# A graph layer's scatter-add: two accumulation tables in HBM in place of three

### What does this kernel compute?

```python
# N_NODES = 6250, IN_CH = OUT_CH = 128, EDGE_DIM = 32
def _L0_gnn_ref(x, row, col, norm, edge_attr, W, b):
    msg_x = norm[:, None] * x[col]
    agg = jax.ops.segment_sum(msg_x, row, num_segments=N_NODES)
    msg_e = norm[:, None] * edge_attr
    agg_e = jax.ops.segment_sum(msg_e, row, num_segments=N_NODES)
    out = jnp.concatenate([agg, agg_e], axis=1)
    return out @ W + b
h = jnp.maximum(_layernorm(x, axis=-1), 0.0)
x = x + _L0_gnn_ref(h, src, dst, edge_weight, edge_attr_32, L0_gnn_W, L0_gnn_b)
```

### Which lines change?

The third table goes. The scatters alternate between two tables, the clearing of the third table ahead of the first turn is left out, and the end loads and adds two tables per slab.

```diff
-TABLES = 3
+TABLES = 2
...
-        acc_in = [area_h, area_g, area_x]
+        acc_in = [area_h, area_g]
...
                 sp.dma_start(all_at(g_dram, cuts[i], cuts[i + 1]), g_sb[:, cuts[i]:cuts[i + 1], :]).then_inc(g_out, 16)
-            clear_table(2)
...
                 if r == 0:
                     sp.wait_ge(T_ready, STEPS * (TURNS + 1))
-                if r == 2:
-                    sp.wait_ge(O_ready, NB * (TURNS + 1))
```

### Where does the old version spend its time?

One profiled execution on the slowest core, in us unless ns is written; L12 is line 12 of the kernel. 1 busy time (PEld: TensorE's weight loads), 2 busy tenths in 40 slices (PEclk: granted clock), 3 DMA queues, 4 the chain that ended last, 5 costly groups with the idle time before them and its releaser, 6 DMA issues.

```text
span 2250.4 us, 48081 instructions
## 1 busy us (share of the span) xinstructions
PE 1849.4 (82%) x14192; PEld 1615.8 (72%) x14192; DVE 1774.5 (79%) x4080; ACT 1054.9 (47%) x2545; POOL 1706.6 (76%) x1017
## 2 busy tenths in 40 slices
PE   2588889878899888989989898988989899888760
PEld 2477778767778777777777777777777787777650
DVE  5577788878798787878978787987879888887534
ACT  2454454545455454545545454544545455544310
POOL 3188888888788888878888887888887888878820
PEclk7799999989899999989999999998999999999765
DMA  8555555455545555554555555455555545554316
GB/s 230 186 96 82 77 76 84 75 78 89 78 72 89 79 89 82 79 87 72 91 79 81 88 78 90 70 89 81 78 88 80 92 71 88 77 85 57 33 11 230
DMA packets 274237, 199.02 MB, mean 88 GB/s; under 512 B 92635, under 2 KB 245922, under 8 KB 273424
## 3 DMA queue, kind: packets, MB, share of 16 engines
q0 software_dynamic: 142848, 64.45, 31.7%
q1 hardware_dynamic: 129342, 126.25, 19.4%
q10 hardware_dynamic: 1744, 4.60, 0.7%
HBM read 114.17 MB, written 81.64 MB: 87 GB/s over the span
## 4 chain that ended last, share of the span: by engine, by line
PE 42%; issue 15%; DVE 15%; DMA 11%; POOL 9%; ACT 2%; DVEq 1%; SPq 1%; POOLq 0%; ACTq 0%
PE Mr_ps L1070 12%; PE Or_ps L1080 11%; DMA table<-area_g,index 10%; POOL table L659 9%; PE R_ps L1048 7%; DVE area_x L830 6%; PE Ms_ps L1014 5%; PE Ys_ps L1024 5%; DVE area_x L821 4%; PE TC_ps L1061 3%; DVE OH L816 2%; DVE xb_sb L975 1%; DVE xb_sb L838 1%; ACT X_s L502 1%; ACT area_h L533 1%
## 5 line engine op out<-in xcount | busy, mean ns | idle before, releaser
L659 POOL DMA_INDIRECT table<-area_g,index x992 | 1685.4, 1699 | 438.6 <-issue 248.9
L1070 PE MATMUL Mr_ps<-area_x 124*128 124x128 f32 x3038 | 441.6, 288 | 125.3 <-DVE area_x L830 124.2
L838 DVE TENSOR_TENSOR xb_sb<-xb_sb,Or_ps 128x512 f32<-128x512 f32 (+1 forms) x403 | 262.4, 651 | 344.2 <-PE Or_ps L1080 343.1
L549 ACT COPY area_x<-Mr_ps 128x512 f32<-128x512 f32 (+1 forms) x403 | 226.3, 561 | 628.8 <-PE Mr_ps L1070 625.2
L1048 PE MATMUL R_ps<-OH,pay 128*101 128x512 bf16 x1860 | 517.6, 388 | 3.7 <-DVE OH L816 2.2
L1070 PEld LDWEIGHTS Mr_ps<-area_x 124*128 124x128 f32 x3038 | 382.8, 196 | 174.6 <-DVE area_x L830 170.3
L1080 PE MATMUL Or_ps<-G_r,area_x 128*128 128x128 f32 x3038 | 437.4, 288 | 46.5 <-ACT area_x L549 44.1
L1080 PEld LDWEIGHTS Or_ps<-G_r,area_x 128*128 128x128 f32 x3038 | 407.6, 202 | 93.4 <-issue 69.4
L816 DVE TENSOR_SCALAR OH<-wide,pos,valid 128x1520 bf16<-128x1520 f16 x620 | 452.9, 731 | 0.1
L830 DVE SCALAR_TENSOR_TENSOR area_x<-ramp,area_x 124x128 f32<-124x128 f32 x1519 | 431.2, 343 | 0.0
L1014 PE MATMUL Ms_ps<-area_g,X_s 128*97 128x128 f32 x1984 | 303.1, 286 | 63.7 <-issue 59.0
(11 more groups left out here) (114 smaller groups left out, 958.1 us busy)
## 6 DMA issues: line engine op xcount, KB each, us to landing
src_bc<-src_by_chunk_rows SPq DMA_DIRECT2D x124, 512.0 KB
ea_s<-in_edge_attr_dram SPq DMA_DIRECT2D x124, 128.0 KB
table<-area_g,index POOLq DMA_INDIRECT x992
ea_r<-in_edge_attr_dram SPq DMA_DIRECT2D x31, 320.0 KB
table<-zeros SPq DMA_DIRECT2D x3, 3136.0 KB, 17.8
G_s<-g_rows SPq DMA_DIRECT2D x124, 32.0 KB
area_h<-table SPq DMA_DIRECT2D x7, 448.0 KB, 7.2
area_g<-table SPq DMA_DIRECT2D x7, 448.0 KB, 10.3
```

The costliest lines, as they stand in the source:

```text
L549: act.copy(M_r[:, (par + 1 + j) % 2, 0:k, :], Mr_ps[:, 0:k * P].rearrange("p (k c) -> p k c", c=P)).then_inc(Mr_set, 1)
L659: pool.indirect_dma_start(tables[r], bass.IndirectOffsetOnAxis(index[:, s, k:k + 1], 0), rows[:, s, k, 0:F], None, bounds_check=bound, oob ...
L838: dve.tensor_tensor(xb_sb[:, h0:h0 + k, :], xb_sb[:, h0:h0 + k, :], Or_ps[:, 0:k * P].rearrange("p (k c) -> p k c", c=P), ALU.add).then_in ...
L1070: last = pe.matmul(Mr_ps[:, i * P:(i + 1) * P], XT[0:SLOTS, s % 2, h0 + i - HIS[s], 0:P], LW[0:SLOTS, (par + 1 + j) % 2, i, :], start=True ...
```

### How long did it take before?

| | before |
|---|---|
| median of 3 runs | 2261.21 us (2254.92 to 2268.23) |
| profiled execution: its time / its span | 2252.51 / 2250.4 us |
| TensorE matmul busy | 1849.4 us, 82%, mean granted clock 0.925 |
| VectorE busy | 1774.5 us, 79% |
| GpSimd busy | 1706.6 us, 76%, of which the scatters 1685.4 us |
| ScalarE busy | 1054.9 us, 47% |
| GpSimd's DMA queue | 31.7% of 16 engines' span |
| longest shares of the chain that ended last | PE 42%, issue 15%, DVE 15%, DMA 11%, POOL 9% |

### What happened to the run time?

The edit cost 13.6% of the run time.

| | before | after |
|---|---|---|
| median | 2258.07 us (2237.44 to 2268.23, 4 runs) | 2562.12 us (2556.77 to 2570.24, 4 runs) |
| profiled execution: time / span | 2252.51 / 2250.4 us | 2556.77 / 2554.7 us |
| scatters: first start, last start | 102.1, 2151.7 us | 96.0, 2475.6 us |
| one scatter every | 2.07 us | 2.40 us |
| mean scatter instruction | 1.70 us | 1.77 us |

The ratio is 1.136, with a 95% interval of 1.1275 to 1.145: slower, by about half of what was forecast. The two spans differ by 304 us: 330 us more between the first and the last scatter, 6 us less ahead of them, 20 us less behind them. Of the 330 us, 73 us are longer scatter instructions (1685.4 against 1758.7 us in all) and about 257 us are longer idle time of GpSimd ahead of them.

A forecast was written before the change was run, and what follows sets the result against it. GpSimd's scatters were taken as the bound: 102 + 991 x 2.75 = 2827 us to the last start, landing near 2832, plus an end of 35 us gives 2868, about 2870 us with launch; range 2720 to 3000.

The forecast's parts named there:

- GpSimd's scatters set the pace: Main loop: 992 scatters, one every 2.07 us against a floor of 2.0 us, leave GpSimd about 97% taken.
- the round of one table: Scatters into one table: about 5.1 us to the landing plus 0.4 us until the next scatter starts, together 5.5 us.
- 3.25 us for the transfer from the chain of waits: Scatter's DMA: added to 1.85 us for 5.1 us to the landing; the chain showed transfers of 3.29 and 4.50 us.
- 0.4 us to the next start: Main loop: time from a landing at 130.39 us to the next scatter's start at 130.81 us.
- its pace of 2.75 us: Main loop with two tables: one scatter every 5.5 / 2 = 2.75 us, against 2.07 us.
- the way to the other side: Two-table loop: transfers land in about 2 us, rounds fit two 2.07 us periods, 2245 us; over 0.5% faster had chance 0.03.
- a usual round that two tables cannot hide: Main loop: a usual round of 5.5 us exceeds two periods, so the pace stretches to about 2.75 us.
- almost exactly: Main loop before: three periods of 1.85 us, 5.55 us, hide the 5.5 us round almost exactly.
- 13 us off the end: End of 48 us: seven additions of 1.1 us and some waiting for the third table's load go, leaving 35 us.
- mostly covered: After the last scatter: TensorE's closing work, some 50 us behind it, is mostly covered by scatters still queued.

### Why the prediction had the direction and missed the size

**Main cause, and what the prediction had right.** It said that GpSimd's scatters set the pace, and that waiting for the landing of the scatter before last into the same table, instead of the third last, would stretch that pace. The runs bear the second part out, and that wait, for landings that come late, is the main cause of the loss: one scatter starts every 2.40 us instead of 2.07 with two tables, 330 us over the whole loop, while the kernel as a whole lost 304 us. With the third table put back for the scatters alone, and only the end left short, the kernel took 2209 and 2232 us against 2258 before. With a single table it took 4417 us. The first part holds for the kernel after, where GpSimd and its DMAs have 29% each of the chain that ended last; in the kernel before, TensorE had the largest share of it.

**Where it failed: the round of one table.** The prediction made it 5.5 us, as 1.85 us for the instruction and its gap, 3.25 us for the transfer from the chain of waits, and 0.4 us to the next start; half of that was its pace of 2.75 us. Measured, the mean round is 4.80 us and the pace 2.40. The transfer's figure already holds the instruction. In the one-table kernel, where only one scatter can be meant, the chain's piece of 3.18 us begins with the scatter's own start, at 1021.27 us, and the next scatter starts at 1025.20. A round that nothing disturbs is about 4.05 us: 3.3 to the landing, 0.75 to the next start. In the trace of before, the piece that begins at 105.19 us is that of the second scatter, and not the rest of the first one's; GpSimd's timeline has the starts of both:

```profile
102.14 2.75 POOL L659 DMA_INDIRECT table<-area_g,index  x1 [72.92 <-DVE index L766]
105.19 1.56 POOL L659 DMA_INDIRECT table<-area_g,index  x1 [0.30 <-issue]
```

So the instruction was counted twice: 1.85 us too much, and the 0.4 us to the next start was some 0.35 us too little. The Trainium skill, in "Perfetto Trace Analysis", section "DMA Instruction — SWDGE (GPSIMD)", says that the shown end of such an instruction is the end of descriptor generation, and that the DMA engines may begin before it. The one-table kernel's trace agrees on the end, with a landing 1.6 us behind it; the DMA engines' share there was 0.00 until the instruction had ended.

**What the right round would have said, and what filled the rest.** Half of 4.05 us is 2.02 us, below the 2.07 us at which the scatters ran. By undisturbed rounds alone two tables would have cost nothing, an outcome that the prediction gave only as the way to the other side. So the right direction was partly luck: the prediction's reason for it, a usual round that two tables cannot hide, was not there. The cost lies in the late ones. With three tables a scatter has three periods of 1.85 to 2.07 us, some 5.5 to 6.2 us, to land and be noticed; 1.5 to 2 us of lateness vanish in it, and the claim that three tables hide a round "almost exactly" was wrong. With two tables it has 3.7 to 4.1 us, and nearly every lateness is waited for. Two sources were shown:

- The load of the next group's source numbers, 512 KB. With its bytes nearly gone the two-table kernel fell from 2573 to 2475 us, and rounds that began beside the load fell from 5.96 to 5.00 us. The Trainium skill, "DMA: Bandwidth & Descriptors", section "Queues, rings and completion order", says that each DMA engine takes turns between queues, a packet at a time; the runs agree in so far as bytes taken off SyncE's queue let the scatters of GpSimd's queue land sooner. Whether the delay arises in the DMA engines or in the memory is not shown.
- VectorE's work on data in SBUF that runs as a scatter begins, above all instructions with two inputs there, one behind the other: the scatter instruction is held nearly until they end. Its mean is 1.77 us where it needs 1.55. With 302 us more of two-input work the scatters grew by 245 us and the kernel by 202 us, to 2764; with 349 us more of one-input, 16-bit work neither grew, though a single scatter that began under such an instruction took 1.99 us.

As an estimate: 0.25 us on the mean instruction raised the pace by 0.21 us, so the 0.22 us of stretch in the changed kernel stand for about 0.19 us, and the load stands for 0.10. Taken from 2.40 us they leave 2.11, near the 2.02 of undisturbed rounds; the remaining 0.09 us is not explained. What these two cost the three-table kernel was not measured.

**The end and the start.** The prediction took 13 us off the end; about 17 came off with the end's part of the change alone, as two tables are loaded and added instead of three, and 6 us off the start without the third clearing. But it also had TensorE's closing work, which follows the last scatter, "mostly covered" by queued scatters. It is not: TensorE still works until about 2517 us, over 40 us behind the last scatter at 2475.6. From the last scatter's start to the end the prediction had 41 us, and 79.1 were measured; these 38 us too little made up for a part of the loop's 350 us too much (991 scatters at 0.35 us).

**The other explanations.** TensorE's mean granted clock fell from 0.925 to 0.877, but this goes with the waiting: it is 0.932 with only the end shortened and 0.714 with one table, where TensorE is busy 48% of the span. The chain after has 7% on TensorE, so its clock does not make the 304 us.

### What carries over to other kernels?

The number of buffers in a ring of waits is to be set by the late landings, not by the usual one: here the usual round fits two tables and the spread of rounds, up to 6 us and more, needs three. Before a figure from the chain of waits is added to an instruction's duration, look up at which instruction's start it begins; a kernel with a single buffer measures the whole round at once. And an engine that feeds DMAs can be held up by work of another engine that no semaphore ties to it; look at what that engine runs as the held instruction begins.

### What did the runs show of the hardware?

GpSimd's indirect scatter took 1.56 us on average where it began while VectorE stood still (350 scatters), and no more than that where it began under VectorE's addition of a PSUM tile to one in SBUF with a one-hot comparison behind it (64 scatters). Begun under a 16-bit comparison with scalars it was held nearly until that ended (1.99 us under one of 0.67 us); one that began 0.14 us ahead of such an end was not held by the next (1.56 us). Float32 comparisons with two SBUF inputs, one behind the other, held it through nearly their whole length: 5.07 us under three of 1.23 us. The Trainium skill, "SBUF — State Buffer", section "Who interferes with whom", says that a VectorE instruction with two SBUF inputs contends with a GpSimd instruction that reads SBUF, and the trace agrees. The same section of the Trainium skill infers that two-input `tensor_tensor` does not stall a DMA's descriptor generation. Here 302 us of it lengthened the instructions that issue an indirect DMA, which reads its row numbers from SBUF, by 245 us, so for such a DMA the measurement decides; which part of the instruction waits is not shown.
